# Loads of A and B issued from ScalarE's program instead of SyncE's, in a kernel of field-pair products

## The chip, the cores and the metric

The kernel runs on one core of one Trainium2 chip. The time is device microseconds of one execution. Before the change the median of 3 runs is 1358.42 us (1357.39 to 1360.64).

## The reference

A and B are float32 tensors of 2048 x 32 x 64 (batch, field, width), W is 32 x 64 x 64. What is computed:

```python
proj = jnp.einsum('bfe,fde->bfd', inputs_A, W)            # one 64 x 64 matrix for each field
p = proj[:, :, None, :] * inputs_B[:, None, :, :]         # every field of proj with every field of B
return p.reshape(B_, F_ * F_, E_)                         # 2048 x 1024 x 64
```

The inputs are 16.8 MB each (and 0.5 MB of W), the output is 536.9 MB. All is float32.

## The kernel before, in words

The batch is cut into 16 blocks of 128 rows, one row in each partition (`BLOCKS`). A block of A or of B is 128 x 2048 values, 1024 KB. Both have two slots (`IN_SLOTS`), used in turn: block n lies in slot n % 2. A trip of the program's loops is two blocks.

TensorE works on a block in 8 groups of 4 fields. For each group it transposes four 128 x 64 pieces of A into `t_psum` (L189). ScalarE copies that to `a_t` (L159). TensorE multiplies it with W into one of four banks `proj` (L201), in program order one group after the other: transpose group g, then project group g. Before it projects group k (counted over all blocks) it waits until VectorE has multiplied up to chunk 2(k - 3), since there are four banks. In block 0, W is transposed in the same way, group by group, and ScalarE copies that too (L152). Before TensorE projects the last group of a block, it waits for A of the next block.

VectorE works on a block in 16 chunks of 2 fields (L248; the first chunk of all is done in two halves, L246 and L248). A chunk multiplies 2 fields of `proj` with all 32 fields of B, 128 x 4096 values, into one of 8 slots of `products`. Before it writes a slot it waits until the store from that slot has landed. Before a block it waits for B of that block.

SyncE's program issues all DMAs, so that they stand in one queue (q1) in this order: the loads of blocks 0 and 1 (L129 to L134, then L102 and L105); then for each block n its 16 stores of 2048 KB (L118), each as soon as its chunk is multiplied, and behind them the loads of A and B of block n + 2 (L102, L105), after a wait until TensorE has transposed all of A of block n. B's slot is free at that point because the 16th store of the block has waited for the last multiply. Blocks 14 and 15 load nothing (`prefetch` is False). The program ends when all stores have landed (L144).

ScalarE's program holds only the copies. GpSimd makes the identity matrix and then does nothing.

Of a DMA with 128 rows, each of the 16 DMA engines moves 8 rows: a load of 1024 KB is 8 packets of 8 KB for each engine, a store of 2048 KB is 8 packets of 16 KB.

Of the kernel before, what the change touches and what calls it, by code (L numbers as in the profile page):

```python
# [5 lines left out]
def bass_field_pair_products(nc: bass.Bass, A: bass.AP, B: bass.AP, W: bass.AP, out: bass.AP):  # L21
# [7 lines left out]
    IN_SLOTS = 2  # L29
    TRIPS = BLOCKS // IN_SLOTS  # L30
# [3 lines left out]
    GROUPS = F // GROUP  # L34
    PROJ_SLOTS = 4
# [3 lines left out]
    CHUNKS = F // FIELDS  # L39
# [4 lines left out]
    a_dram = A.rearrange("(n p) f e -> n p (f e)", p=P)  # L44
    b_dram = B.rearrange("(n p) f e -> n p (f e)", p=P)
# [3 lines left out]
    with ExitStack() as ctx:  # L49
        def sb(name, shape):  # L50
            return ctx.enter_context(nc.sbuf_tensor(name, shape, fp32))
# [4 lines left out]
        def sem(name):  # L56
            return ctx.enter_context(nc.semaphore(name))
# [4 lines left out]
        a_in = sb("a_in", [P, IN_SLOTS, FE])  # L62
        b_in = sb("b_in", [P, IN_SLOTS, FE])
# [13 lines left out]
        a_loaded = [sem(f"a_loaded{s}") for s in range(IN_SLOTS)]  # L77
        b_loaded = [sem(f"b_loaded{s}") for s in range(IN_SLOTS)]
        w_transposed = sem("w_transposed")
        w_copied = sem("w_copied")  # L80
        a_transposed = sem("a_transposed")
        a_copied = sem("a_copied")
        projected = sem("projected")
        multiplied = sem("multiplied")
# [6 lines left out]
        @block.gpsimd  # L91
        def _(pool):

            nc.gpsimd.memset(ident[:], 0.0).then_inc(ident_zeroed, 1)  # L94
            pool.wait_ge(ident_zeroed, 1)
            nc.gpsimd.affine_select(out=ident[:], in_=ident[:], compare_op=ALU.not_equal, fill=1.0, base=0,  # L96
                                    pattern=[[-1, P]], channel_multiplier=1).then_inc(ident_ready, 1)

        @block.sync
        def _(sp):  # L100
            def load_a(n, s):
                sp.dma_start(a_in[:, s, :], a_dram[n, :, :]).then_inc(a_loaded[s], 16)  # L102

            def load_b(n, s):
                sp.dma_start(b_in[:, s, :], b_dram[n, :, :]).then_inc(b_loaded[s], 16)  # L105

            def trip(t, first_trip, prefetch):
                for s in range(IN_SLOTS):
                    n = t * IN_SLOTS + s
                    for c in range(CHUNKS):  # L110
                        e0 = 0
                        if first_trip and s == 0 and c == 0:
                            e0 = FE
                            sp.wait_ge(first_field_multiplied, 1)
                            sp.dma_start(out_dram[0, 0, :, 0:e0],
                                         products[:, 0, 0:e0]).then_inc(first_field_stored, 16)
                        sp.wait_ge(multiplied, n * CHUNKS + (c + 1))
                        sp.dma_start(out_dram[n, c, :, e0:CHUNK],  # L118
                                     products[:, c % OUT_SLOTS, e0:CHUNK]).then_inc(stored[c % OUT_SLOTS], 16)
                    if prefetch:  # L120

                        sp.wait_ge(a_transposed, n * GROUPS + GROUPS)
                        load_a(n + IN_SLOTS, s)
                        load_b(n + IN_SLOTS, s)

            g0, half = GROUP * E, FE // 2
            sp.dma_start(b_in[:, 0, 0:half], b_dram[0, :, 0:half]).then_inc(b_first_loaded, 16)  # L129
            sp.dma_start(w_in[:, 0:1, :], w_dram[:, 0:1, :]).then_inc(w_first_loaded, 16)  # L130
            sp.dma_start(a_in[:, 0, 0:g0], a_dram[0, :, 0:g0]).then_inc(a_first_loaded, 16)
            sp.dma_start(b_in[:, 0, half:FE], b_dram[0, :, half:FE]).then_inc(b_loaded[0], 16)
            sp.dma_start(w_in[:, 1:GROUPS, :], w_dram[:, 1:GROUPS, :]).then_inc(w_rest_loaded, 16)
            sp.dma_start(a_in[:, 0, g0:FE], a_dram[0, :, g0:FE]).then_inc(a_loaded[0], 16)  # L134
            for s in range(1, IN_SLOTS):
                load_a(s, s)
                load_b(s, s)
            trip(0, True, True)
            with sp.Fori(1, TRIPS - 1) as t:
                trip(t, False, True)  # L140
            trip(TRIPS - 1, False, False)
            sp.wait_ge(first_field_stored, 16)
            for s in range(OUT_SLOTS):
                sp.wait_ge(stored[s], 16 * (BLOCKS * CHUNKS // OUT_SLOTS))  # L144

        @block.scalar
        def _(act):
            def group(k, g, first):

                if first:  # L150
                    act.wait_ge(w_transposed, g + 1)
                    nc.scalar.copy(  # L152
                        w_t[:, g * GROUP:(g + 1) * GROUP, :].rearrange("e s (h r) -> e r s h", r=D_ROWS),
                        w_psum[g % 2][:, 0:GROUP * E].rearrange("e (r s h) -> e r s h", r=D_ROWS, s=GROUP),
                    ).then_inc(w_copied, 1)
                act.wait_ge(a_transposed, k + 1)
                if not first or g >= 2:
                    act.wait_ge(projected, k - 1)
                nc.scalar.copy(a_t[:, g % 2, :], t_psum[g % 2][:]).then_inc(a_copied, 1)  # L159

            def trip(t, first_trip):
                for s in range(IN_SLOTS):
                    for g in range(GROUPS):
                        group((t * IN_SLOTS + s) * GROUPS + g, g, first_trip and s == 0)

            trip(0, True)
            with act.Fori(1, TRIPS) as t:
                trip(t, False)

        @block.tensor  # L170
        def _(pe):
# [106 lines left out]
```

## Time and profile before

| | |
|---|---|
| median of 3 runs | 1358.42 us |
| profiled execution, first to last instruction (its span; no separate time is listed for it) | 1354.7 us |
| VectorE busy | 1129.5 us, 83% |
| TensorE matmul, weight load | 381.2 us, 298.1 us |
| ScalarE busy | 78.5 us, 6% |
| q1, the queue of all loads and stores | 99.6% of the time of 16 DMA engines |
| HBM read, written | 34.08 MB, 536.87 MB |
| rate over the span | 421 GB/s |

The profile shows one execution. An engine's share of busy time doesn't say what sets the end; the chain of waits and the waits of each engine do. A queue's share is the time that its packets took, added up over the 16 DMA engines and divided by 16 times the stretch. In a stretch of a few nanoseconds, in which only one or two packets start, that share is above 100%, and share x stretch x 16 gives what those packets took: 381.9% of 10 ns x 16 is 611 ns.

### The profile page before, as it was taken

The page shows a single profiled execution, that of the slowest core. Times are in us where ns is not written, and L with a number is a line of the kernel's source. Part 1 is how long each engine was busy: PE and PEld are TensorE (multiplying, and loading weights), DVE is VectorE, ACT ScalarE, POOL GpSimd, SP SyncE. Part 2 cuts the span into 40 slices and gives each one's busy share as a digit, 9 for nine tenths or more (in the row PEclk, how much of TensorE's full clock was granted, in tenths as well). Part 3 has the DMA queues.
Part 4 walks back from the last instruction along what each step waited for, and adds up shares of the span by engine and source line. Part 5 has one row for each costly group of instructions (what it writes and reads, how often), then busy time and mean ns, then how long its engine had stood idle before and what let it go on. Part 6 is the DMA issues. An engine that isn't in the chain of part 4 may idle for free.

```text
span 1354.7 us, 5238 instructions
## 1 busy us (share of the span) xinstructions
PE 381.2 (28%) x1552; PEld 298.1 (22%) x1552; DVE 1129.5 (83%) x257; ACT 78.5 (6%) x137; POOL 0.7 (0%) x6
## 2 busy tenths in 40 slices
PE   6333322323223232232222322223222332223200
PEld 4222212212222122222222222222222222222200
DVE  7999979879798897988979789797897978979980
ACT  2100000000000000000000000000000000000000
POOL 0000000000000000000000000000000000000000
DMA  9999999999999999999999999999999999999996
GB/s 375 432 402 430 430 426 431 418 432 431 421 430 417 431 431 424 432 417 432 431 421 432 415 432 429 425 432 413 432 429 427 432 414 433 427 425 431 432 431 278
DMA packets 42968, 571.07 MB, mean 422 GB/s; under 512 B 4688, under 2 KB 5840, under 8 KB 6224
## 3 DMA queue, kind: packets, MB, share of 16 engines
q1 hardware_dynamic: 42960, 570.97, 99.6%
q8 instruction: 4, 0.07, 0.0%
q14 instruction: 4, 0.03, 0.0%
HBM read 34.08 MB, written 536.87 MB: 421 GB/s over the span
## 4 chain that ended last, share of the span: by engine, by line
DMA 77%; DVE 17%; issue 2%; PE 0%; SPq 0%; ACT 0%; DVEq 0%
DMA out_dram<-products 77%; DVE products L248 17%; DMA w_in<-in_L_rec_W_dram 0%; PE proj L201 0%; DVE products L246 0%; SPq L118 0%; PE t_psum L189 0%; PE w_psum L181 0%; ACT a_t L159 0%; SPq L129 0%; DVEq L233 0%; DVEq L236 0%
## 5 line engine op out<-in xcount | busy, mean ns | idle before, releaser
L248 DVE TENSOR_TENSOR products<-proj,b_in 128x4096 f32<-128x4096 f32 (+1 forms) x256 | 1127.3, 4415 | 180.3 <-DMA out_dram<-products 180.1
L201 PE MATMUL proj<-w_t,a_t 64*128 64x64 f32 x1024 | 250.7, 423 | 893.4 <-DVE products L248 889.0
L201 PEld LDWEIGHTS proj<-w_t,a_t 64*128 64x128 f32 x1024 | 227.6, 325 | 950.7 <-DVE products L248 758.4
L159 ACT COPY a_t<-t_psum 64x512 f32<-64x512 f32 x128 | 74.1, 579 | 1170.5 <-PE t_psum L189 1170.5
L189 PE MATMUL t_psum<-ident,a_in 128*64 128x128 f32 x512 | 135.7, 418 | 1.6 <-DMA a_in<-in_r_inputs_A_dram 1.6
L189 PEld LDWEIGHTS t_psum<-ident,a_in 128*64 128x64 f32 x512 | 69.0, 158 | 26.4 <-DMA a_in<-in_r_inputs_A_dram 2.0
L246 DVE TENSOR_TENSOR products<-proj,b_in 128x2048 f32<-128x2048 f32 x1 | 2.3, 2292 | 10.0 <-PE proj L201 10.0
L181 PE MATMUL w_psum<-ident,w_in 128*64 128x128 f32 x16 | 5.0, 417 | 6.8 <-DMA w_in<-in_L_rec_W_dram 6.8
L152 ACT COPY w_t<-w_psum 64x256 f32<-64x256 f32 x8 | 3.1, 384 | 25.1 <-PE w_psum L181 25.1
L181 PEld LDWEIGHTS w_psum<-ident,w_in 128*64 128x64 f32 x16 | 1.5, 142 | 7.6 <-issue 5.7
L152 ACT ACT_TABLE_LOAD x1 | 1.3, 1283 | 0.7 <-PEq L266 0.7
L96 POOL TENSOR_SCALAR_AFFINE_SELECT ident<-ident 128x128 f32<-128x128 f32 x1 | 0.3, 294 | 0.2 <-POOL ident L94 0.2
L94 POOL MEMSET ident<- 128x128 f32 x1 | 0.2, 205 | 0.3 <-POOLq L266 0.3
L266 POOL MEMSET const-bfloat16-1.0<- 128x1 bf16 x1 | 0.1, 102 | 0.0
L266 POOL MEMSET const-uint8-127<- 128x1 uint8 x1 | 0.1, 102 | 0.0
L266 POOL MEMSET const-float32-0.0<- 128x1 f32 x1 | 0.1, 99 | 0.2 <-issue 0.2
L266 POOL MEMSET const-float32-1.0<- 128x1 f32 x1 | 0.1, 99 | 0.0
## 6 DMA issues: line engine op xcount, KB each, us to landing
out_dram<-products SPq DMA_DIRECT2D x255, 2048.0 KB, 34.6
a_in<-in_r_inputs_A_dram SPq DMA_DIRECT2D x15, 1024.0 KB, 36.9
b_in<-in_r_inputs_B_dram SPq DMA_DIRECT2D x15, 1024.0 KB, 39.1
out_dram<-products SPq DMA_DIRECT2D x2, 1024.0 KB, 8.3
b_in<-in_r_inputs_B_dram SPq DMA_DIRECT2D x2, 512.0 KB, 5.1
a_in<-in_r_inputs_A_dram SPq DMA_DIRECT2D x1, 896.0 KB, 10.0
w_in<-in_L_rec_W_dram SPq DMA_DIRECT2D x1, 448.0 KB, 8.3
a_in<-in_r_inputs_A_dram SPq DMA_DIRECT2D x1, 128.0 KB, 4.3
```

The source lines that it names most:

```text
L94: nc.gpsimd.memset(ident[:], 0.0).then_inc(ident_zeroed, 1)
L96: nc.gpsimd.affine_select(out=ident[:], in_=ident[:], compare_op=ALU.not_equal, fill=1.0, base=0, pattern=[[-1, P]], channel_multiplier=1) ...
L152: nc.scalar.copy(w_t[:, g * GROUP:(g + 1) * GROUP, :].rearrange("e s (h r) -> e r s h", r=D_ROWS), w_psum[g % 2][:, 0:GROUP * E].rearrange ...
L159: nc.scalar.copy(a_t[:, g % 2, :], t_psum[g % 2][:]).then_inc(a_copied, 1)
L181: last = nc.tensor.transpose(w_psum[g % 2][:, r * P:(r + 1) * P], w_in[:, g, r * E:(r + 1) * E], ident[:])
L189: last = nc.tensor.transpose(t_psum[g % 2][:, q * P:(q + 1) * P], a_in[:, s, col:col + E], ident[:])
L201: last = nc.tensor.matmul(proj[g % PROJ_SLOTS][:, q * E:(q + 1) * E], a_t[:, g % 2, q * P:(q + 1) * P], w_t[:, g * GROUP + q, :], start=Tr ...
L246: nc.vector.tensor_tensor(o[:, 0:r0], p_chunk[:, 0:r0], b_all[:, 0:r0], ALU.mult).then_inc(first_field_multiplied, 1)
L248: nc.vector.tensor_tensor(o[:, r0:FIELDS], p_chunk[:, r0:FIELDS], b_all[:, r0:FIELDS], ALU.mult).then_inc(multiplied, 1)
L266: nc = _bacc.Bacc("TRN2", target_bir_lowering=False, num_devices=1)
```

## The change

SyncE's program no longer loads blocks 2 to 15; it issues the first loads and then only stores. ScalarE's program takes the loads over, in a queue of its own. A of block n + 2 is issued behind ScalarE's last copy of block n, which has itself waited for the transposes. B of block n + 1 (for n from 1 to 14) is issued ahead of the copy of group 4 of block n, after a wait until all chunks of block n - 1 are multiplied, which frees the slot. The loads of blocks 0 and 1, the stores and the work of all other engines stay as they are.

```diff
@@ SyncE's program
-                    if prefetch:
-
-                        sp.wait_ge(a_transposed, n * GROUPS + GROUPS)
-                        load_a(n + IN_SLOTS, s)
-                        load_b(n + IN_SLOTS, s)
...
-            trip(0, True, True)
-            with sp.Fori(1, TRIPS - 1) as t:
-                trip(t, False, True)
-            trip(TRIPS - 1, False, False)
+            trip(0, True)
+            with sp.Fori(1, TRIPS) as t:
+                trip(t, False)
@@ ScalarE's program
+            def load_a(n, s):
+                act.dma_start(a_in[:, s, :], a_dram[n, :, :]).then_inc(a_loaded[s], 16)
+
+            def load_b(n, s):
+                act.dma_start(b_in[:, s, :], b_dram[n, :, :]).then_inc(b_loaded[s], 16)
+
...
-            def trip(t, first_trip):
-                for s in range(IN_SLOTS):
+            def trip(t, first_trip, prefetch):
+                for s in range(IN_SLOTS):
+                    n = t * IN_SLOTS + s
                     for g in range(GROUPS):
-                        group((t * IN_SLOTS + s) * GROUPS + g, g, first_trip and s == 0)
-
-            trip(0, True)
-            with act.Fori(1, TRIPS) as t:
-                trip(t, False)
+                        if g == PROJ_SLOTS and (prefetch or s == 0) and not (first_trip and s == 0):
+
+
+                            act.wait_ge(multiplied, n * CHUNKS)
+                            load_b(n + IN_SLOTS - 1, 1 - s)
+                        group(n * GROUPS + g, g, first_trip and s == 0)
+                    if prefetch:
+
+                        load_a(n + IN_SLOTS, s)
+
+            trip(0, True, True)
+            with act.Fori(1, TRIPS - 1) as t:
+                trip(t, False, True)
+            trip(TRIPS - 1, False, False)
```

## Rows read from the trace of the kernel before

**Rows 1.** The page: its head, busy time of each engine, the main DMA queue.

```profile
span 1354.7 us, 5238 instructions
...
PE 381.2 (28%) x1552; PEld 298.1 (22%) x1552; DVE 1129.5 (83%) x257; ACT 78.5 (6%) x137; POOL 0.7 (0%) x6
...
q1 hardware_dynamic: 42960, 570.97, 99.6%
```

**Rows 2.** The page: the chain that ended last, shares of the span by engine.

```profile
DMA 77%; DVE 17%; issue 2%; PE 0%; SPq 0%; ACT 0%; DVEq 0%
```

**Rows 3.** The waits: who waited for whom, us in total, times, longest us.

```profile
ACT a_t L159 <- PE t_psum L189: 1170.5, 128, 15.2
PE proj L201 <- DVE products L248: 889.0, 122, 12.9
...
DVE products L248 <- DMA out_dram<-products: 180.1, 219, 6.6
```

**Rows 4.** The chain in order of time, 1150 to 1320: start us, us, what.

```profile
1152.85 4.44 DVE products L248
...
1237.23 4.43 DVE products L248
...
1276.46 4.44 DVE products L248
...
1315.43 4.42 DVE products L248
```

**Rows 5.** Windows: start:end, length, busy (x) of five engines, PEclk, DMA share, GB/s.

```profile
89.00:104.00 15.00, 5.16 (x22) 3.89 (x21) 15.00 (x4) 1.16 (x2) 0.00 (x0) 1.00 1.01 376
...
927.00:947.00 20.00, 5.91 (x24) 4.62 (x24) 14.55 (x4) 0.58 (x1) 0.00 (x0) 1.00 1.00 401
960.00:1000.00 40.00, 12.93 (x54) 10.27 (x53) 36.50 (x9) 2.32 (x4) 0.00 (x0) 1.00 1.01 431
...
1240.00:1300.00 60.00, 13.65 (x56) 11.02 (x56) 54.37 (x13) 2.32 (x4) 0.00 (x0) 1.00 1.01 431
```

**Rows 6.** DMA queues, window 165.15:165.16 (10 ns): packets, MB, share of 16 engines.

```profile
q1 hardware_dynamic: 1, 0.02, 381.9%
q14 instruction: 1, 0.01, 193.1%
```

**Rows 7.** DMA queues, window 1179.63:1179.64 (10 ns), load packets.

```profile
q1 hardware_dynamic: 2, 0.02, 386.2%
```

**Rows 8.** Line L102, the issues of A.

```profile
L102 SPq DMA_DIRECT2D a_in<-in_r_inputs_A_dram x15: 503/939/1252, 3.7 to 1158.1; - x15
...
DMA to landing us min/median/max: 11.8/36.9/38.1
```

**Rows 9.** Line L105, the issues of B.

```profile
L105 SPq DMA_DIRECT2D b_in<-in_r_inputs_B_dram x15: 956/1120/1309, 4.2 to 1159.1; - x15
...
DMA to landing us min/median/max: 13.8/39.1/39.5
```

**Rows 10.** The page: issues of stores, KB each, us from issue to landing.

```profile
out_dram<-products SPq DMA_DIRECT2D x255, 2048.0 KB, 34.6
```

**Rows 11.** Timeline of ScalarE, one copy of many: start us, us, what, idle before.

```profile
223.47 0.58 ACT L159 COPY a_t<-t_psum 64x512 f32<-64x512 f32 x1 [9.15 <-PE t_psum L189]
```

**Rows 12.** DMA queues, window 165.455:165.465 (10 ns), behind a fetch of 8 KB.

```profile
q1 hardware_dynamic: 1, 0.02, 449.4%
```

**Rows 13.** DMA queues, window 175.850:175.856 (6 ns), behind a fetch of 8 KB.

```profile
q1 hardware_dynamic: 1, 0.02, 1000.0%
```

**Rows 14.** DMA queues, window 185.110:185.114 (4 ns), behind a fetch of 8 KB.

```profile
q1 hardware_dynamic: 1, 0.02, 1164.1%
```

**Rows 15.** DMA queues, window 1232.117:1232.118 (1 ns), behind a fetch of 8 KB.

```profile
q1 hardware_dynamic: 2, 0.03, 9500.0%
```

**Rows 16.** DMA queues, window 121.45:121.46 (10 ns), a fetch of 16 KB.

```profile
q8 instruction: 1, 0.02, 551.2%
```

**Rows 17.** DMA queues, window 122.32:122.33 (10 ns), the packet behind it.

```profile
q1 hardware_dynamic: 1, 0.02, 633.8%
```

More of the change, by code:

```diff
@@ L105, in load_b, with trip @@
                 sp.dma_start(b_in[:, s, :], b_dram[n, :, :]).then_inc(b_loaded[s], 16)
-            def trip(t, first_trip, prefetch):
+            def trip(t, first_trip):
                 for s in range(IN_SLOTS):
```

## The prediction

> **What bounds the kernel now.** I read the head of the page first. The queue q1, which carries all loads and stores, took 99.6% of the time of the 16 DMA engines, and VectorE, the busiest compute engine, is busy 83% [rows 1]. The chain that ended last is 77% DMA [rows 2]. The waits say the same from VectorE's side: it waited 180.1 us, in 219 times, for a store to free a slot of products [rows 3]. So the bytes and the time an engine needs per packet set the end. The reader is to see that ScalarE's and TensorE's idle time (1170.5 and 889.0 us) is slack [rows 3].
>
> What is a load worth in this stream? The chain goes round in links of eight stores (eight slots): a slot is multiplied in 4.4 us, its store lands some 34.5 us later. The last link, with no load in it, is 1315.43 - 1276.46 = 38.97 us, or 4.87 us for a store of 2048 KB. The two links from 1152.85 to 1237.23 hold sixteen stores and one pair of loads (A and B of a block, 2048 KB together): 84.38 us, so the pair cost 84.38 - 2 x 38.97 = 6.44 us [rows 4]. At the stores' rate it would be 4.87. The pair's excess is 1.57 us, and 14 pairs pass behind stores (blocks 2 to 15): 22.0 us, the most that this change could give. The windows agree: 431 GB/s in stretches of stores alone, 401 and 376 GB/s in two that hold a pair [rows 5]. A load's packet is not slow by itself: two packets of 8 KB took 386.2% of 16 engines x 10 ns = 618 ns, 309 each, while a store's of 16 KB took 381.9% of the same = 611 ns [rows 6, 7]. So the excess lies in some slow packets, not in all of them.
>
> **The change part by part.** *Taken from SyncE:* 14 waits for a_transposed and 28 issues at 0.94 (A) and 1.12 us (B) median [rows 8, 9], some 2.1 us in a block during which SyncE issues no store. Worth nothing: a store lands 34.6 us after its issue [rows 10], since seven others stand ahead of it, so the DMA engines never run out; that is also why nothing new appears when the 2.1 us go.
>
> *Put on ScalarE:* the same 28 issues, 1.0 to 1.3 us each, and 14 waits for "block n-1 all multiplied" ahead of B. ScalarE reaches group 4 of block n only after TensorE has projected group 3, which itself waited for the multiply of chunk 16n: the new wait has always been met and costs nothing. Behind the issue stands the copy of a_t for the next group, 0.58 us of work, and TensorE's projection behind it. A copy comes every 9.15 + 0.58 = 9.7 us [rows 11], and the projections run up to four groups (eight chunks) ahead of VectorE; 1.3 us disappear in that, and would be seen only if the lead were under one chunk (4.87 us). Cost 0.
>
> *Moved in time:* A(n+2) is issued after ScalarE's last copy of block n, about when VectorE is at chunk 6 of 16, and TensorE wants it 18 chunks later (18 x 4.87 = 88 us). B(n+1) is issued at the start of block n and is wanted 16 chunks later, 78 us. Even the slowest landing of today, 39.5 us [rows 9], would do. No new wait for loads, cost 0.
>
> *Moved to another queue, which is what decides:* a load used to stand behind some seven stores in q1, eight load packets per engine and load in one burst. In its own queue it is served beside the stores. If each engine takes turns, each of the 14 x 2 x 8 = 224 load packets of an engine stands alone between two 16 KB store packets. No load of before does that, but fetched instructions do: they come on queues of their own, and are the nearest rows. There are four of 8 KB, three amid stores and one as a load ends. One took 193.1% of 160 ns = 309, like a load's packet [rows 6], and the store packets that start as the four end took 719 ns (449.4% of 160 ns), 960 (1000% of 96), 745 (1164.1% of 64) and 909 (1520 for two packets, the other 611) [rows 12 to 15]. Over 611 this is 108, 349, 134 and 298 ns, mean 222. (That the next store packet is of the same engine follows only from its start, 306 ns after the fetch's.) A fetch of 16 KB costs more: it took 882 ns (551.2%) and the store packet behind it 1014 (633.8%), 0.67 us over two normal packets [rows 16, 17].
>
> Bounds: nothing per packet (the engines overlap the two streams wholly, and the 22 us come back: -22), 0.108 x 224 = 24 us at the lowest row, 0.222 x 224 = 50 at the mean, 0.349 x 224 = 78 at the highest, 0.67 x 224 = 150 at the 16 KB fetch. Each of these four includes what mixing costs, so the old excess of 22.0 is taken off: +2, +28, +56, +128. I take the middle between the lowest and the mean, 0.165 us: all four fetches are first packets of a queue that had been idle, and the later ones of a run of eight should be nearer the lowest. 0.165 x 224 = 37.0; 37.0 - 22.0 = +15.0 us.
>
> A rule of the Trainium skill can be held against the step. The Trainium skill, "DMA: Bandwidth & Descriptors", section "Queues, rings and completion order", says that a DMA engine goes round-robin between the queues that have work, a packet at a time. The trace agrees as far as it goes: a fetch starts while stores are on either side of it [rows 6, 12]. By this rule every load packet would do the same, which is the 224 of the sum; were a whole load served in one turn, the same price would be paid 28 times only (the first rival).
>
> **The sum.** Traced execution: span 1354.7 us [rows 1]; the median of the runs is 1358.4, 3.7 us above it, which I keep. 1354.7 + 3.7 + 0 + 0 + 0 + 15.0 = 1373.4 us.
>
> **Rivals.** *Hidden, faster.* What the fetches show is the start of an idle queue, paid once for each load and not for each packet: 28 x 0.222 = 6.2 us, and the burst's excess goes: 1358.4 - 22.0 + 6.2 = 1342.6 us. For it: today's slow packets come where all engines turn to reading at once, and taking turns spreads the reads over three times as long; loads land early and no slot waits for a burst. Against: the store packet behind an 8 KB fetch was slow in all four cases although the load packets of one queue pass straight into stores. It decides if a load packet beside stores costs under 22.0/224 = 0.098 us. Range 1336 to 1355.
>
> *No change.* The loads get their descriptors only after the stores issued before them, or each engine just shares its time and the old excess stays as it is; then landing stays near 37 us or falls, and the bytes take as long as before: 1358.4, 1355.7 to 1361.1. For it: the same 571 MB through engines that are 99.6% busy [rows 1]. Against: the excess of 22 us arises from how the streams meet, and that is changed. The Trainium skill has this as a rule ("DMA: Bandwidth & Descriptors", section "Issuing engines are not separate DMA queues"): DMAs started by different engines run on the same 16 DMA engines and interleave, and the second issuer saves only issuing time. By that rule it would be 1358.4, as the issuing time is hidden.
>
> *Much slower.* Each load packet costs as a 16 KB fetch does, 0.67 us: 1358.4 + 128 = 1486. For it: its row is as real as the others [rows 16, 17]. Against: that fetch is twice as long. 3 in 100.
>
> **How the numbers follow.** Slower by the price per packet (0.11 to 0.35 us, 1361 to 1415): 0.44, with the much slower case 0.47. Hidden: 0.36, of which all but a little ends under 1355.7. No change (within 0.2%, 2.7 us, about what a measurement of this kernel can tell): 0.17. The likeliest is slower; 1373.4. For 8 in 10 the range must take in most of the hidden case: 1339 leaves some 0.08 below, 1400 some 0.10 above. The likeliest case alone has 1361 to 1400.
>
> **What would show it.** Two queues in the page's part 3, together again near 99%; store packets beside loads at 720 to 960 ns; GB/s in the slices with loads under 400 and for longer; loads landing in 10 to 20 us instead of 37 and 39 [rows 8, 9]. VectorE's waits for stores rise by what the span rises, its busy time stays 1129.5. Right in size if a block takes 84.38 + 15.0/14 = 85.5 us. Hidden is shown by blocks near 83.3 us, no change by 84.4. I am wrong in the cover if VectorE shows waits for TensorE, or TensorE for a load. The whole is wrong if a load packet in its own queue turns out to cost a store packet nothing.

## The result, and the profile after

The changed kernel took 1351.73 us (median of 4 runs, 1350.58 to 1353.51), the kernel before 1358.59 us in the same series: a ratio of 0.9952, 95% interval 0.9938 to 0.9966. It is faster by 6.9 us or 0.5%. Run again later beside other kernels it took 1350.53 us, ratio 0.9949 (0.9936 to 0.9963). The prediction was 1373.4 us, slower. The time lies in the stated range, but on the other side of the kernel before: the prediction was wrong.

The page of the changed kernel: head, slices, queues, HBM, the group of VectorE's multiply (its line is now L242) and the issues.

```profile
span 1349.9 us, 5324 instructions
...
GB/s 379 419 423 427 427 429 427 430 426 425 425 427 425 431 423 429 423 431 426 426 425 424 427 428 424 425 424 425 433 426 425 426 425 431 422 432 431 428 428 333
...
q1 hardware_dynamic: 38928, 541.61, 94.9%
q10 hardware_dynamic: 4032, 29.36, 5.1%
...
L242 DVE TENSOR_TENSOR products<-proj,b_in 128x4096 f32<-128x4096 f32 (+1 forms) x256 | 1127.5, 4415 | 174.8 <-DMA out_dram<-products 174.7
...
out_dram<-products SPq DMA_DIRECT2D x255, 2048.0 KB, 37.1
a_in<-in_r_inputs_A_dram ACTq DMA_DIRECT2D x14, 1024.0 KB, 12.7
b_in<-in_r_inputs_B_dram ACTq DMA_DIRECT2D x14, 1024.0 KB, 12.8
```

The change does what it says: 4032 packets now go through a second queue, q10, and a load lands 12.7 us after its issue instead of 36.9 and 39.1 [rows 8, 9]. Both queues together fill the DMA engines as q1 did alone [rows 1]. VectorE's multiplies took the same, and its waits for stores fell from 180.1 [rows 3] to 174.7 us, by about what the span fell.

The rate in the kernel before, in the same 40 slices; note the last number of each, the last 34 us of the span.

```profile
GB/s 375 432 402 430 430 426 431 418 432 431 421 430 417 431 431 424 432 417 432 431 421 432 415 432 429 425 432 413 432 429 427 432 414 433 427 425 431 432 431 278
```

Before, the rate fell in the slices that hold much of a pair of loads, to 402 to 421 in most of them, and was 430 to 433 between. After, it is 419 to 433 throughout. But the mean rate hardly rose. What rose most is the last slice, 278 to 333 GB/s. The chain says what a block takes (compare [rows 4]): some of its links in order of time (start, us, what), changed kernel.

```profile
184.36 4.44 DVE products L242
...
1108.34 4.44 DVE products L242
...
1192.58 4.44 DVE products L242
...
1270.99 4.44 DVE products L242
1310.29 4.42 DVE products L242
```

and the kernel before, at the same point of the stream:

```profile
180.76 4.44 DVE products L248
...
1192.56 4.44 DVE products L248
```

Twelve blocks took 1008.22 us after and 1011.80 before: 84.02 and 84.32 us for a block, 0.30 x 14 = 4.2 us. In the chain's last link, without loads, eight stores took 39.30 us after and 38.97 before [rows 4]. So it isn't that loads or stores became cheap. The next reading shows what moved.

**The tail shows how far the DMA engines have drifted apart.** Each of the 16 engines moves its own eight rows of every DMA and goes on to the next without waiting for the others. A slot is free, and the program ends, only when the slowest has landed its share. In the last 30 us there is nothing left to issue; the DMA share of that window says how long the engines that are done stand idle. Windows as in [rows 5], the kernel before, then the changed kernel, then its second run:

```profile
1324.70:1354.70 30.00, 0.00 (x0) 0.00 (x0) 0.00 (x0) 0.00 (x0) 0.00 (x0) 1.00 0.60 258
```

```profile
1319.90:1349.90 30.00, 0.00 (x0) 0.00 (x0) 0.00 (x0) 0.00 (x0) 0.00 (x0) 1.00 0.76 322
```

```profile
1317.00:1347.00 30.00, 0.00 (x0) 0.00 (x0) 0.00 (x0) 0.00 (x0) 0.00 (x0) 1.00 0.85 359
```

Before, (1 - 0.60) x 30 = 12.0 us of an average engine's time pass after its last packet; after, 7.2 and 4.5 us. Taken from the spans: 1354.7 - 12.0 = 1342.7, 1349.9 - 7.2 = 1342.7, 1347.0 - 4.5 = 1342.5. The average DMA engine works as long as before, within 0.2 us. The slowest one is nearer to it. I call (1 - share) x 30 the lag, and the span less the lag the mean work. About 1 us of every lag is the time from the last packets to the end of the program, and is no drift.

The last 20 us of the kernel before, in pieces of 5 us:

```profile
1334.70:1339.70 5.00, 0.00 (x0) 0.00 (x0) 0.00 (x0) 0.00 (x0) 0.00 (x0) 1.00 0.91 390
1339.70:1344.70 5.00, 0.00 (x0) 0.00 (x0) 0.00 (x0) 0.00 (x0) 0.00 (x0) 1.00 0.35 151
1344.70:1349.70 5.00, 0.00 (x0) 0.00 (x0) 0.00 (x0) 0.00 (x0) 0.00 (x0) 1.00 0.24 105
1349.70:1354.70 5.00, 0.00 (x0) 0.00 (x0) 0.00 (x0) 0.00 (x0) 0.00 (x0) 1.00 0.11 49
```

So about ten engines are done by 1340, and five or six (0.35 x 16) carry the last 15 us. The trace also has the time at which each engine landed its share of each DMA. By these the drift grows all along. In the kernel before an average engine is ahead of the slowest by 2.4 us around 280 us, 4.6 around 680 and 10.9 at the end; in the changed kernel by 1.5, 3.9 and 6.3. Between the first and the last engine lie 15.1 and 8.0 us at the end, and it is this distance that the expectations below speak of.

### The profile page after: what moved, and what is told of

It is laid out like the page before. It is cut to its first block, busy times and chain, and to the rows that moved or that the text cites. A ratio compares the mean times of both kernels' runs of the same rounds, so it can differ in the third digit from the quotient of the medians.

```text
span 1349.9 us, 5324 instructions
## 1 busy us (share of the span) xinstructions
PE 381.4 (28%) x1552; PEld 298.0 (22%) x1552; DVE 1129.7 (84%) x257; ACT 78.5 (6%) x137; POOL 0.7 (0%) x6
## 3 DMA queue, kind: packets, MB, share of 16 engines
q1 hardware_dynamic: 38928, 541.61, 94.9%
q10 hardware_dynamic: 4032, 29.36, 5.1%
## 4 chain that ended last, share of the span: by engine, by line
DMA 77%; DVE 17%; issue 3%; PE 0%; SPq 0%; ACT 0%; DVEq 0%
DMA out_dram<-products 77%; DVE products L242 17%; DMA a_in<-in_r_inputs_A_dram 0%; DVE products L240 0%; PE proj L195 0%; SPq L103 0%; PE t_psum L183 0%; ACT a_t L143 0%; SPq L109 0%; SPq L108 0%; DVEq L227 0%; DVEq L246 0%; DVEq L230 0%
## 5 line engine op out<-in xcount | busy, mean ns | idle before, releaser
L242 DVE TENSOR_TENSOR products<-proj,b_in 128x4096 f32<-128x4096 f32 (+1 forms) x256 | 1127.5, 4415 | 174.8 <-DMA out_dram<-products 174.7
## 6 DMA issues: line engine op xcount, KB each, us to landing
a_in<-in_r_inputs_A_dram ACTq DMA_DIRECT2D x14, 1024.0 KB, 12.7
```

What stands on the lines that cost most here:

```text
L242: nc.vector.tensor_tensor(o[:, r0:FIELDS], p_chunk[:, r0:FIELDS], b_all[:, r0:FIELDS], ALU.mult).then_inc(multiplied, 1)
```

## The experiments

All times are against the kernel before, in the same series (1357.8 to 1358.7 us). The table has each kernel's time (median), ratio, and lag and mean work from its one trace. The kernel before was traced once, in an execution at the low end of its times.

| kernel | us | ratio (95%) | span | share of last 30 us | lag | mean work |
|---|---|---|---|---|---|---|
| before | 1358.6 | | 1354.7 | 0.60 | 12.0 | 1342.7 |
| changed | 1351.7 | 0.9952 (0.9938 to 0.9966) | 1349.9 | 0.76 | 7.2 | 1342.7 |
| changed, again | 1350.5 | 0.9949 (0.9936 to 0.9963) | 1347.0 | 0.85 | 4.5 | 1342.5 |
| sp_a_early | 1372.5 | 1.0097 (1.0082 to 1.0112) | 1370.3 | 0.31 | 20.7 | 1349.6 |
| a_only_act | 1363.0 | 1.0039 (1.0024 to 1.0053) | 1358.7 | 0.57 | 12.9 | 1345.8 |
| b_only_act | 1364.4 | 1.0031 (1.0008 to 1.0054) | 1362.7 | 0.45 | 16.5 | 1346.2 |
| act_pair | 1352.7 | 0.9952 (0.9936 to 0.9968) | 1350.5 | 0.72 | 8.4 | 1342.1 |
| no_loads | 1276.8 | 0.9402 (0.9389 to 0.9414) | 1274.3 | 0.94 | 1.8 | 1272.5 |
| sbuf_src | 1346.0 | 0.9911 (0.9897 to 0.9924) | 1344.1 | 0.93 | 2.1 | 1342.0 |
| pool_loads | 1348.6 | 0.9929 (0.9915 to 0.9942) | 1349.0 | 0.85 | 4.5 | 1344.5 |
| sp_halves | 1350.7 | 0.9946 (0.9932 to 0.9959) | 1349.5 | 0.79 | 6.3 | 1343.2 |
| act_halves | 1347.9 | 0.9925 (0.9912 to 0.9939) | 1345.9 | 0.79 | 6.3 | 1339.6 |
| act_pair_halves | 1346.7 | 0.9920 (0.9906 to 0.9933) | 1344.8 | 0.80 | 6.0 | 1338.8 |
| act_quarters | 1349.0 | 0.9932 (0.9919 to 0.9946) | 1347.1 | 0.62 | 11.4 | 1335.7 |

**Queue or time?** Four kernels, the parts of the change one by one. First, sp_a_early: everything in SyncE's queue, A issued earlier.

```diff
+                        if prefetch and c == CHUNKS // 2 - 1:
+                            sp.wait_ge(a_transposed, n * GROUPS + GROUPS)
+                            load_a(n + IN_SLOTS, s)
                     if prefetch:
-                        sp.wait_ge(a_transposed, n * GROUPS + GROUPS)
-                        load_a(n + IN_SLOTS, s)
                         load_b(n + IN_SLOTS, s)
```

> All loads stay in SyncE's queue; only A is issued earlier, behind the 8th store of a block, so that A and B are no longer one burst. Theory Q (the gain of the change comes from the load's own queue, in which load packets alternate with store packets): no gain, 1358.6 us within 2, and DMA engines as far apart at the end as in the kernel before (some 15 us). Theory T (the gain comes from the moved time, two short bursts instead of a long one): 1351.7, as the changed kernel.

Measured: 1372.45 us, 0.97% slower than before. Neither theory had that. Its last 30 us:

```profile
1340.30:1370.30 30.00, 0.00 (x0) 0.00 (x0) 0.00 (x0) 0.00 (x0) 0.00 (x0) 1.00 0.31 132
```

A lag of 20.7 us: with twice as many changes from stores to loads in one queue, the slowest engine falls behind almost twice as far. The mean work rose too, by 6.9 us. So the moved time is not what helped; in SyncE's queue it costs 14 us.

act_pair, against the changed kernel: ScalarE's queue, both loads ahead of group 4.

```diff
                             act.wait_ge(multiplied, n * CHUNKS)
+                            load_a(n + IN_SLOTS - 1, 1 - s)
                             load_b(n + IN_SLOTS - 1, 1 - s)
...
-                        load_a(n + IN_SLOTS, s)
```

> Both loads in ScalarE's queue, but issued together ahead of group 4, one burst of 16 load packets per engine in a block instead of two of 8. Theory Q with a price per burst (the slow store packets stand only at a burst's start): 14 bursts fewer at some 0.45 us, 1345 to 1349 us. Theory Q with a price per packet: as the changed kernel, 1351.7. Theory T: the long burst is back, 1358.6.

Measured: 1352.72 us, the same ratio as the changed kernel. That rejects theory T, and also my price per burst: half as many bursts gave nothing.

a_only_act and b_only_act, also against the changed kernel: one of the two loads goes back into SyncE's queue, behind a block's stores. The edit of a_only_act in part; b_only_act does the same with load_a, behind a wait for a_transposed.

```diff
@@ SyncE's program
+                    if prefetch:
+                        load_b(n + IN_SLOTS, s)
...
@@ ScalarE's program
-                        if g == PROJ_SLOTS and (prefetch or s == 0) and not (first_trip and s == 0):
-
-
-                            act.wait_ge(multiplied, n * CHUNKS)
-                            load_b(n + IN_SLOTS - 1, 1 - s)
```

> A is issued from ScalarE as in the changed kernel, B from SyncE behind a block's stores as before. Theory Q: half of the gain, about 1355 us. Theory T: all of the gain, 1351.7, since A and B are apart.

> B is issued from ScalarE as in the changed kernel, A from SyncE behind a block's stores as before; both are issued at nearly the same time. Theory Q: half of the gain, about 1355 us. Theory T: no gain, 1358.6.

Measured: 1363.00 and 1364.38 us, ratios of 1.0039 and 1.0031, so 0.4 and 0.3% slower than before. The runs of b_only_act scatter more than any other kernel's: twelve from 1356.6 to 1370.3 us, five of them among the times of the kernel before (1356.5 to 1362.0); its trace is of one at 1364.8. The expectation of half the gain was wrong for both. The parts don't add: each half keeps one change from stores to loads per block in SyncE's queue (lag 12.9 and 16.5) and adds mean work (1345.8 and 1346.2). With uncut loads there is a gain only when none of the later ones is left in SyncE's queue.

**What makes the engines drift?** no_loads leaves the 28 later loads out of the kernel before, so that all blocks use A and B of blocks 0 and 1 (the waits for the loads are changed to match).

```diff
                     if prefetch:
-                        sp.wait_ge(a_transposed, n * GROUPS + GROUPS)
-                        load_a(n + IN_SLOTS, s)
-                        load_b(n + IN_SLOTS, s)
+                        pass
```

> The kernel before without the 28 later loads: all blocks use the A and B of blocks 0 and 1, nothing else changes. If a pair costs 6.44 us on the slowest DMA engine, 1358.6 - 14 x 6.44 = 1268.4 us. Theory D (the DMA engines drift apart because of the loads): first and last engine land the last store within 2 us of each other instead of 15. Rival D2 (some engines are slower at stores too): they still end 10 us or more apart. What loads cost in the changed kernel is then its time minus this one.

sbuf_src keeps them in the same places of the same queue, but reads a constant tile in SBUF. It leaves out reading A and B of blocks 2 to 15.

```diff
-                        load_a(n + IN_SLOTS, s)
-                        load_b(n + IN_SLOTS, s)
+                        sp.dma_start(a_in[:, s, :], src[:, :]).then_inc(a_loaded[s], 16)
+                        sp.dma_start(b_in[:, s, :], src[:, :]).then_inc(b_loaded[s], 16)
```

> As the kernel before, in SyncE's queue and at its times, but the 28 later loads take their 1024 KB from a constant tile in SBUF instead of from HBM (so A and B of blocks 2 to 15 are not read). Theory H (the excess of a load among stores in one queue comes from reading HBM): 22 us go, 1337 us, and the engines end within 3 us of each other. Rival (it comes from the change between kinds of transfer in one queue): 1358.6 us, 15 us apart.

The last 30 us of no_loads, then of sbuf_src:

```profile
1244.30:1274.30 30.00, 0.00 (x0) 0.00 (x0) 0.00 (x0) 0.00 (x0) 0.00 (x0) 1.00 0.94 401
```

```profile
1314.10:1344.10 30.00, 0.00 (x0) 0.00 (x0) 0.00 (x0) 0.00 (x0) 0.00 (x0) 1.00 0.93 398
```

Both end with the engines together: lags of 1.8 and 2.1 us. Stores alone don't drive them apart, nor do 28 transfers into the same tiles from SBUF. Reading HBM among the stores does. sbuf_src took 1346.03 us; it won 12 us of the 22 expected, and its mean work is that of the kernel before (1342.0). So what reading HBM adds to the time, against reading SBUF, is the lag.

no_loads took 1276.77 us, not 1268.4. Its page, and the last links of its chain:

```profile
GB/s 375 429 427 425 426 427 427 429 427 428 427 427 426 426 427 427 428 427 427 428 427 428 426 425 427 427 427 428 427 427 428 427 425 426 426 427 428 426 428 403
```

```profile
1156.39 4.43 DVE products L246
1195.29 4.44 DVE products L246
1234.99 4.42 DVE products L246
```

In this kernel stores alone run at 425 to 429 GB/s, not at 431: the last two links took 38.90 and 39.70 us. The 38.97 us that the prediction took from the last link is the fast end. All 28 loads cost the kernel before 1357.76 - 1276.77 = 80.99 us, 5.78 a pair. At 8 packets of 0.309 us a load they would take 28 x 2.47 = 69.2 us. The excess was at most 11.8 us, not 22.0.

**Is ScalarE's queue special?** pool_loads takes them out of SyncE's program and issues them from GpSimd's, which was free, with semaphores of their own.

```diff
+            for t in range(TRIPS - 1):
+                for s in range(IN_SLOTS):
+                    n = t * IN_SLOTS + s
+                    pool.wait_ge(a_transposed, n * GROUPS + GROUPS)
+                    load_a(n + IN_SLOTS, s)
+                    pool.wait_ge(multiplied, n * CHUNKS + CHUNKS)
+                    load_b(n + IN_SLOTS, s)
```

> The later loads are issued from GpSimd's program in its queue, A behind the last transposes of a block, B behind its last multiply. Theory Q (what counts is a queue apart from the stores, whichever): 1351.7 us within 3. Rival (ScalarE's queue is special): 1358.6 or above.

Measured: 1348.59 us, a lag of 4.5. As theory Q has it, another queue apart from the stores does as well.

**Packets of a load.** Three kernels cut the loads by columns, one in SyncE's queue, two in ScalarE's (`for h in range(K)`: columns h x 2048 / K to (h + 1) x 2048 / K; the waits count K x 16 for each load).

```diff
-                act.dma_start(a_in[:, s, :], a_dram[n, :, :]).then_inc(a_loaded[s], 16)
+                for h in range(2):
+                    act.dma_start(a_in[:, s, h * FE // 2:(h + 1) * FE // 2],
+                                  a_dram[n, :, h * FE // 2:(h + 1) * FE // 2]).then_inc(a_loaded[s], 16)
```

> The changed kernel with each load issued as two of half the columns back to back: the same bytes at the same times, 16 packets of 4 KB instead of 8 of 8 KB per engine and load. Price per burst: no change, 1351.7 us within 2. Price per load packet (0.04 us by the trace of the changed kernel): 224 x 0.04 = +9, 1361 us. At the 0.165 us of the prediction it would be +37.

> The kernel before, all in SyncE's queue, with each later load cut into two of half the columns (16 packets of 4 KB instead of 8 of 8 KB per engine and load), issued at the same places. Theory S (in the shared queue the price stands on each change from stores to loads): still one such change in a block, so 1357.8 us, engines 15 us apart at the end. Rival P (smaller packets of a load are cheaper in any queue): 1350 to 1354, and less apart.

> The changed kernel with each load cut into four of 512 columns: 32 packets of 2 KB per engine and load. The kernel with halves took 1347.9, the changed one 1351.7. If smaller packets among stores are cheaper: 1343 to 1347. If halves were already the best and the count of packets begins to tell (0.03 us each, 672 more than with 8 KB): 1355 or more.

act_halves took 1347.87 us, sp_halves 1350.73, act_quarters 1349.04. Twice as many packets beside stores cost nothing more; in ScalarE's queue their mean work even fell by 3.1 us against the changed kernel, with quarters by 7.0. The store packets show where (SyncE's queue q1, 60 to 1220 us: packets, MB, share; the changed kernel, halves, quarters):

```profile
q1 hardware_dynamic: 32031, 466.48, 94.9%
q1 hardware_dynamic: 32124, 467.92, 94.8%
q1 hardware_dynamic: 32234, 469.45, 94.6%
```

466.48 MB are 28,472 store packets of 16 KB. Each, with its part of the small packets that end a DMA, took 94.9% of 16 x 1160 us / 28,472 = 0.619 us in the kernel with load packets of 8 KB, 0.616 with 4 KB and 0.613 with 2 KB. Between the loads of the changed kernel, from 280 to 316 us, it is 0.613 too:

```profile
q1 hardware_dynamic: 1060, 15.48, 100.5%
```

sp_halves is the surprise: with all loads in SyncE's queue, behind the same stores, it gained 7.5 us, as much as the change itself. Theory S, a price on each change from stores to loads whatever is behind it, falls: the lag there is 6.3 instead of 12.0. In ScalarE's queue, quarters lose by lag (11.4) much of what they win in mean work. That lag is one engine's (windows of act_quarters):

```profile
1337.10:1342.10 5.00, 0.00 (x0) 0.00 (x0) 0.00 (x0) 0.00 (x0) 0.00 (x0) 1.00 0.06 26
1342.10:1347.10 5.00, 0.00 (x0) 0.00 (x0) 0.00 (x0) 0.00 (x0) 0.00 (x0) 1.00 0.05 20
```

A share of 0.06 is one of 16: for the last 10 us one engine works alone.

act_pair_halves joins the two.

> Both loads of a block together in ScalarE's queue, each cut into two of half the columns. Packets of 4 KB set the time and bursts don't: 1347.9 as with A and B apart. The two are of use together: 1343 to 1346.

Measured: 1346.66 us, 0.80% faster than before, ratio 0.9920. Its interval (0.9906 to 0.9933) reaches over that of act_halves (0.9912 to 0.9939), so the pairing itself isn't shown to help. It lies below the changed kernel's, run beside it (0.9936 to 0.9963): of the kernels that read all their inputs it is the fastest seen.

> The changed kernel once more, unchanged, as the measure of the others on this chip: 1351.7 us within 1.5, engines 8 us apart at the end.

That control came out at 1350.53 us, lag 4.5: the lag varies by 3 us between executions of one kernel, and the span with it.

## Why the prediction was wrong, point by point

**What bounds the kernel.** Right as far as it went: the DMA engines, and no wait for a load or for TensorE came up. What was missing is that "99.6% busy" is a mean over 16 engines and says nothing of how they end. The last slice of the page, 278 GB/s, was there to be read. The ratio of the last 30 us (0.60) would have shown 12 us that no cheaper packet gives back, only a smaller lag.

**The excess of 22.0 us, "the most that this change could give".** Mis-sized. It took 38.97 us for eight stores from one link and laid the rest of two other links to the loads. Against a kernel without loads a pair cost 5.78 us, not 6.44, and the excess was 11.8 us in all. Read on the slowest engine, the 22.0 is about the sum of two things. One is slow packets: in the kernel before, from 60 us on, load packets took 0.347 us on average instead of 0.309, which is 8.6 us for an average engine, and store packets took 4.0 us more in all than at 0.611 each. The other is the drift of the slowest engine, 10.9 us. Without loads not all of that comes back, because there the stores themselves are slower: 0.617 us for a store packet of no_loads on average, 59% of them over 0.613 and hardly one over 0.65, which is 11.2 us over 0.611 each. The step from there to "gone" failed too. In mean work nothing was gained; the change won 4.8 us of lag in one trace, 7.5 in the other. In the changed kernel all load packets take 0.309 us, and some store packets are slow instead: 12.7 us over 0.611 each. The slow packets changed places and weren't fewer.

**The price of a load packet beside stores, 0.165 us.** This is the step that turned the sign. Loads and stores do take turns in the changed kernel, as predicted. The queues in the stretch 945.2:949.5 of the changed kernel:

```profile
q1 hardware_dynamic: 91, 1.26, 68.6%
q10 hardware_dynamic: 88, 0.66, 36.0%
```

1.26 and 0.66 MB are 77 store packets and 80 load packets, one to one. The Trainium skill's rule ("DMA: Bandwidth & Descriptors", section "Queues, rings and completion order"), turns between queues packet by packet, agrees with this. In this stretch the turns cost nothing: q1's packets took 68.6% of 16 x 4.3 us = 47.2 us, 0.61 us for a store packet, as in a stream of stores [rows 6]. Near the start of a burst there are slow ones. The stretch 943.5:945.2:

```profile
q1 hardware_dynamic: 29, 0.44, 75.2%
q10 hardware_dynamic: 23, 0.19, 26.1%
```

Here 27 store packets took 75.2% of 27.2 us = 20.5 us, 0.76 us each; 0.15 x 27 / 16 = 0.25 us for an engine. Over the whole load the price is a little higher, and it is paid at every load. From 60 to 1220 us, 27 loads, a store packet took 0.6186 us against 0.6127 between loads (the lines of the changed kernel above), so 0.0059 x 28,472 / 16 = 10.5 us for an average engine, or 0.05 us for each of its 27 x 8 = 216 load packets. Packet by packet the trace says the same: 846 store packets took over 0.65 us, and what they took over 0.611 is 11.3 us for an engine. So the price is a third of the 0.165, 11 us and not 37 for 224 packets. Of the signs that the prediction named, the early landing of the loads came (12.7 us); slices under 400 GB/s and blocks of 85.5 us did not (419 and more, 84.02). The fetches of rows 12 to 15 were real, but a lone packet from an idle queue is not a model of the third or seventh packet of a run of eight. Nor is it a fixed price for each burst or load: counted in the same way, act_pair with half the bursts has 10.5 us, while act_halves, with the same bursts of the same bytes in twice the packets, has 6.4, and act_quarters 0.3. Why smaller load packets disturb the stores less is open.

**The sum with what was measured.** With 0.05 in place of 0.165 the prediction's own sum gives 1358.4 - 22.0 + 11 = 1347.4 us: the sign is right, the size isn't. For an average engine some 12 us of slow packets left (8.6 + 4.0) and some 12 came (12.7), so its work stayed at 1342.7. From 60 to 1220 us q1 moved in the kernel before, then in no_loads:

```profile
q1 hardware_dynamic: 35943, 494.17, 100.6%
q1 hardware_dynamic: 33996, 495.14, 100.6%
```

In the changed kernel it is 466.48 + 28.31 = 494.79 MB in both queues. So the mean rate is the same with loads in one queue, in two, and without. The term that made the time is one the prediction did not have, the lag of the slowest engine.

**The steps costed at nothing.** They held. The 28 issues on ScalarE took 0.34 (A) and 0.37 us (B) and not the 1.0 to 1.3 that the prediction gave them, its copies and TensorE's work went on as before, and VectorE waited for stores only. Line L127 in the changed kernel, against 0.94 us in [rows 8]:

```profile
L127 ACTq DMA_DIRECT2D a_in<-in_r_inputs_A_dram x14: 335/344/392, 39.9 to 1106.2; - x14
```

**The rivals.** "Hidden, faster" had the right sign, and a load packet does cost less than its limit of 0.098 us. But its 1342.6 us gave back the same 22.0, and its price of 0.222 us for a load was too low (10.5 us / 27 = 0.39). That the time fell is no proof of its mechanism: neither the packets nor the burst's excess won anything in mean work. "No change" followed the rule of the Trainium skill ("DMA: Bandwidth & Descriptors", section "Issuing engines are not separate DMA queues") that a second issuer saves only issuing time. The mean work agrees with it within the reading (1342.7 and 1342.7). The time doesn't: 6.9 us came from how far the slowest engine trails.

**What stays open.** Shown: the gain is a smaller lag at equal mean work; the drift needs reads from HBM (sbuf_src, no_loads), and it depends on how often and with what packets they come in between the stores. Not shown: why some engines lose more than others at such a read, why the loads' own queue or packets of 4 KB make them lose less, why in SyncE's queue two short bursts in a block are worse than one long, why store packets are slower on average in the kernels whose engines stay together, and why packets of 2 KB leave one engine behind. It may be a matter of where the rows lie in HBM; no run tested that.

## What to carry to other kernels

Where DMA sets the time, ask not only how busy the queues are but how the 16 engines end: (1 - DMA share) of a window at the very end, after the last issue, is the time lost to the slowest one. Here it fell from 12.0 to 7.2 and 4.5 us at the same mean work, and that is the whole gain between the traces. Take the price of a load from a run without loads, not from one link of the chain. Put loads in a queue without stores, all of them, and try packets of half the size: here a queue of their own gave 0.5%, half packets in it 0.75%, and half packets in the stores' own queue 0.5% as well, while moving only one of two loads cost 0.3 to 0.4%.

## What was not expected of the hardware

- Sixteen DMA engines with equal work drift apart. At the end of 1354.7 us the average one is 10.9 us ahead of the slowest when HBM loads stand among stores in one queue (a lag of 12.0), 19.8 us when there are twice as many bursts of half the length (20.7), and 0.8 us when there are none (1.8).
- In one queue with the stores it is some of the 8 KB load packets that are slow (0.347 us on average, 0.309 when undisturbed); in a queue of their own none is, and some store packets are. The sum for an average engine is the same, some 12 us.
- The same 1024 KB load took SyncE 0.94 (A) and 1.12 us (B) to issue between stores [rows 8, 9], and ScalarE 0.34 and 0.37 us.
- Load packets of 4 KB among 16 KB store packets lowered the time by 7.5 us even in the stores' own queue (1350.73 against 1358.26 us).
